# A shorter first block list, earlier padding rows and tile fetches three pairs apart in a mixture-of-experts decoder layer

## The chip, the cores and the metric

The kernel runs on one core of a Trainium2 chip. Its metric is the device time of one execution in microseconds (us); where several runs are timed, the median counts.

## The reference

One decoder layer on 16 sequences of 128 tokens with 256 features: a compressed self-attention, a grouped cross-attention, and a mixture of 32 experts. The change touches only what follows the routing of the last part:

```python
probs = softmax(x @ gate_weight.T)
top_vals, top_idx = top_k(probs, 8)
cum = cumsum(top_vals / sum(top_vals))
active = arange(8) < min(sum(cum < 0.8) + 1, 8)       # at most 8, here at most 7 are ever sent
rw = top_vals * active / sum(top_vals * active)
for e in range(32):                                    # every expert
    g, u = split(x @ gate_up[e].T, 2)
    out += (silu(g) * u) @ down[e].T * combine[:, e]
```

## The kernel before

**Two halves.** The first half goes over the 16 tiles of 128 tokens, one after the other: both attentions, the gate, and then GpSimd (POOL) writes each token's row seven times into a table `rows` in HBM, once for each of seven experts, at a place that belongs to that expert. The second half goes over blocks of 128 rows of `rows`, each block of one expert. There are `NBLK` = 144 blocks, taken as `NPAIR` = 72 pairs. The weights of all experts lie in SBUF.

**One pair q.** SyncE (SP) loads the two blocks of pair q (L322 and L323) into one of `FEED` = 4 buffers. TensorE (PE) transposes them (`T_`, L1262), multiplies by the first weights (`gu`, L1311), transposes (`hT_`, L1327) and multiplies by the second weights (`dn`, L1337). ScalarE (ACT) moves PE's results out of PSUM and takes the tanh; VectorE (DVE) works out the token numbers `dst` and the weights `w` (`meta`) and the gated product (`ab`); POOL writes the two results row by row into a second table `parts` (L441). In PE's program, turn q is `T_(q+2)`, `gu(q+1, 0)`, `hT_(q)`, `gu(q+1, 1)`, `dn(q)`, so the transposes of a pair stand two pairs ahead of its last product.

**What SP does in a pair.** SP's program is a plain list. Before it loads pair q it waits until pair q-4 has been transposed and DVE has its `w` and `dst`. Each load first reads the block's number from a table in SBUF, then issues one DMA of 148.5 KB. Behind the loads of a pair come the padding rows that stand for this pair in `PADS_SP`, and a finished tile's store, if one is due:

```python
for q in range(NPAIR):
    if 2 * q == NA:
        sp.wait_ge(S["lists"], 4)
        sp.wait_ge(S["padded"], 16 * NE)
        sp.wait_ge(S["dummy"], 16)
        ...
    if q >= FEED:
        sp.wait_ge(S["XT"], nth("XT", q - FEED))
        ...
    for j in range(2):
        ...
    pads(sp, PADS_SP.get(q, ()))
    if q - 11 in FETCH:
        store(FETCH[q - 11])
```

**Padding rows.** Each expert's last block is rarely full. `pads` writes a block of 128 empty rows (152 KB) behind the last row of an expert, again with a read of a table and one DMA (L236 and L237). ACT does this for experts 0 to 9 behind pairs 1 to 10, SP for experts 10 to 31. A block that may hold padding rows must not be loaded before all 32 have landed (`padded`).

**Two lists of blocks.** So that the second half can start while the last two tiles are still being routed, a first list of `NA` blocks is made from the counts after tile 13: only blocks that are already full. The second list holds the other `NLATE` blocks and is made during pairs 2 and 4. SP's wait for `padded` stands at the first pair of the second list.

**Adding up.** When all blocks with tokens of the first tiles are done, ACT fetches a tile's seven parts per token from `parts` (896 KB, L604) behind the pairs named in `FETCH`; DVE adds them behind the third and fourth pair after that (`first_sums`, two operations over 512 columns, L962 and L964; `other_sums`, three over 256, L971 to L975), and SP stores the tile behind the eleventh. `DONE` gives for each group of tiles the number of pairs that must have been written to `parts`; it is worked out from `NA`. Tiles 14 and 15 are fetched behind the last pair.

Of the kernel before, what the change touches and what calls it, by code (L numbers as in the profile page):

```python
# [25 lines left out]
NPAIR = NBLK // 2  # L26
EPOCH = (5, 10, 13, 15)
SEEN = EPOCH[2] + 1
NA = 52
NLATE = NBLK - NA  # L30
DUMMY = NE * (SLOTS + 1)
REG = SLOTS + 1
# [1 line left out]
PITCH = 304  # L34
NRING = 5
PADS_ACT = {q: (q - 1,) for q in range(1, 11)}
PADS_SP = {4: (10, 11), **{q: (q + 7,) for q in range(5, 25)}}
DONE = [(max(NA + NE, SENT * (last + 1) + NE) + 1) // 2 for last in EPOCH]
FETCH = {**{44 + 2 * b: b for b in range(6)}, **{57 + 2 * b: 6 + b for b in range(5)}, **{67 + 2 * b: 11 + b for b in range(3)}}
LATE = (2, 4)  # L40
FEED = 4
NDST = 8
# [34 lines left out]
def decoder_kernel(nc, x, xT, ctxT, maskT, wgu, wd, gateT, wtokv, wcompT, woutresT, wc2l, wqkv, gb, bout, bo,  # L77
# [4 lines left out]
    with ExitStack() as ctx:  # L82
# [151 lines left out]
        def pads(eng, experts):  # L234
            for n in experts:
                row = eng.value_load(tbl_i[0:1, 2 * NBLK + n:2 * NBLK + n + 1], min_val=0, max_val=NE * REG * P - P)  # L236
                eng.dma_start(rows[bass.ds(row, P), :], pad[:, :]).then_inc(S["padded"], 16)  # L237
# [11 lines left out]
        def _(sp):  # L249
# [47 lines left out]
            def store(b):  # L297
                sp.wait_ge(S["fadd"], nth("fadd", b))
                sp.dma_start(out[b], total[b % 4]).then_inc(S["out"][b % 4], 16)
# [9 lines left out]
# [3 lines that stand above are left out]
# [12 lines left out]
                if q == 4:  # L324
                    sp.wait_ge(S["lists"], 3)
# [3 lines that stand above are left out]
                    kept.append(FETCH[q - 11])  # L329
            for b in range(NB):  # L330
# [114 lines left out]
        def _(act):  # L445
# [149 lines left out]
            def fetch(b):  # L595
                epoch = sum(last < b for last in EPOCH)
                if b == 0 or EPOCH[epoch - 1] == b - 1:
                    for q in range(DONE[epoch] - FEED, DONE[epoch]):
                        stored(act, q)
                if 3 <= b < NB - 2:  # L600
                    act.wait_ge(S["fsum"], nth("fsum", b - 3, 4))
                elif b >= NB - 2:
                    act.wait_ge(S["Y"], nth("Y", NPAIR - 1))
                act.dma_start(fin[place(b)], parts[b * P * SENT:(b + 1) * P * SENT, :].rearrange("(p k) d -> p (k d)", k=SENT)).then_inc(S["fin"][place(b)], 16)  # L604

            tanh(0)
            for q in range(NPAIR):
# [8 lines left out]
                pads(act, PADS_ACT.get(q, ()))  # L616
                if q in FETCH:
                    fetch(FETCH[q])
            for b in range(NB - 2, NB):
# [3 lines left out]
        def _(dve):  # L623
# [217 lines left out]
            def chosen(n):  # L841
                v.tensor_scalar(ge[:, 0:n], iota_i[:, 0:n], excl[:, :], None, ALU.is_ge).then_inc(S["cums"], 1)

            def picked(n):
                v.tensor_scalar(pick[:, 0:n], oh[:, 0:n], ecol, None, ALU.mult).then_inc(S["pick"], 1)
                v.scalar_tensor_tensor(pick[:, n:2 * n], iota_i[:, 0:n], v2[:, :], oh[:, 0:n], ALU.add, ALU.mult).then_inc(S["pick"], 1)
# [21 lines left out]
            def la2(_):  # L868
# [4 lines left out]
                v.scalar_tensor_tensor(v2[:, :], old[:, :], eblk, excl[:, :], ALU.add, ALU.subtract).then_inc(S["cums"], 1)  # L873
                chosen(NA)
                dve.wait_ge(S["cums"], 4)
                v.scalar_tensor_tensor(oh[:, 0:NA], iota_i[:, 0:NA], incl[:, :], ge[:, 0:NA], ALU.is_lt, ALU.mult, accum_out=taken[:, :]).then_inc(S["cums"], 1)
                dve.wait_ge(S["cums"], 5)
                picked(NA)

# [31 lines left out]
            def late_list(q):  # L911
                if q == LATE[0]:
                    dve.wait_ge(S["cums"], 6)
                    dve.wait_ge(S["grp"], 13)
                    v.tensor_tensor(incl[:, :], excl[:, :], nmine[:, :], ALU.add).then_inc(S["cums"], 1)
                    v.scalar_tensor_tensor(v2[:, :], low[:, :], eblk, excl[:, :], ALU.add, ALU.subtract).then_inc(S["cums"], 1)
                    chosen(NLATE)
                    dve.wait_ge(S["cums"], 9)
                    v.scalar_tensor_tensor(oh[:, :], iota_i[:, 0:NLATE], incl[:, :], ge[:, :], ALU.is_lt, ALU.mult).then_inc(S["cums"], 1)
                    dve.wait_ge(S["cums"], 10)  # L920
                    picked(NLATE)
                elif q == LATE[1]:
                    dve.wait_ge(S["cums"], 11)
                    listed(NA, NLATE, found)
# [34 lines left out]
            def first_sums(b):  # L959
                f = fin[place(b)]  # L960
                dve.wait_ge(S["fin"][place(b)], 16 * (b // 3 + 1 if b < NB - 2 else 1))
                v.tensor_tensor(two_rows, f[:, 0:2 * D], f[:, 2 * D:4 * D], ALU.add).then_inc(S["fsum"], 1)  # L962
                dve.wait_ge(S["fsum"], nth("fsum", b, 1))
                v.tensor_tensor(two_rows, two_rows, f[:, 4 * D:6 * D], ALU.add).then_inc(S["fsum"], 1)  # L964
# [17 lines left out]
            for q in range(NPAIR):  # L982
# [5 lines left out]
                late_list(q)  # L988
                if q - 3 in FETCH:
                    first_sums(FETCH[q - 3])  # L990
# [443 lines left out]
```

## Time and profile before

| | |
|---|---|
| time, median of 3 runs | 627.08 us (626.16 to 628.66) |
| the profiled execution: its own time | 629.08 us |
| its span, first to last instruction | 627.2 us |
| mean granted TensorE clock | 0.946 of full speed |
| second half: first load issued, last product of pair 71 | 317.2 us, 607.5 us |

The profiled execution took 2.0 us longer than the median run, and 1.9 us of its time lie outside its span. All times below are from the start of the span.

### The profile page before, as it was taken

The numbers are of one execution on the slowest core, as the hardware profiler recorded it, in microseconds if no ns is written. First come the engines' busy times: TensorE is split into PE (matmuls) and PEld (weight loads), VectorE is DVE, ScalarE is ACT, GpSimd is POOL, SyncE is SP. The second block draws the span as 40 slices with busy tenths as digits, with TensorE's granted clock in tenths as the row PEclk, the third lists the DMA queues.
The fourth block names the chain that finished last, engine by engine and source line by source line (L and its number), as shares of the span: only waits on it lengthen the run. The fifth ranks groups of instructions, "written<-read, shape, count | busy, mean of one in ns | idle before, by whom it ended". The sixth has DMA issues, their size and how long they took to land.

```text
span 627.2 us, 13730 instructions
## 1 busy us (share of the span) xinstructions
PE 522.4 (83%) x3369; PEld 417.4 (67%) x3369; DVE 385.2 (61%) x1890; ACT 333.7 (53%) x837; POOL 336.0 (54%) x492
## 2 busy tenths in 40 slices
PE   4789989999999999988658698889988888879860
PEld 2667767777777767766547577767766777668740
DVE  4457767777766777775655253454443547776875
ACT  3477767767677767764414344455544544444530
POOL 3122367576666667665667554555544545555560
PEclk9999999999999999998859798999998988998995
DMA  6324357422222222111147576566444476977855
GB/s 193 127 77 136 97 163 211 145 79 88 79 83 86 86 96 86 62 70 71 61 148 219 190 235 189 185 179 190 106 134 128 152 247 214 318 227 232 254 165 190
DMA packets 52317, 94.04 MB, mean 150 GB/s; under 512 B 10022, under 2 KB 41422, under 8 KB 52050
## 3 DMA queue, kind: packets, MB, share of 16 engines
q1 hardware_dynamic: 36050, 44.70, 25.1%
q0 software_dynamic: 12288, 32.15, 13.6%
q10 hardware_dynamic: 3904, 16.31, 8.1%
q8 instruction: 32, 0.52, 0.3%
q14 instruction: 43, 0.35, 0.2%
HBM read 53.76 MB, written 43.54 MB: 155 GB/s over the span
## 4 chain that ended last, share of the span: by engine, by line
PE 53%; issue 14%; ACT 12%; DVE 7%; DMA 4%; SPq 4%; another core or an unknown queue 3%; POOL 2%; ACTq 0%; POOLq 0%; DVEq 0%
PE bank L1311 10%; PE bank L1337 6%; ACT KA L529 5%; PE bank L1163 4%; PE bank L1015 4%; PE bank L1170 3%; PE bank L1262 3%; ACT Q L452 3%; PE bank L1327 3%; PE bank L1185 3%; DMA pool_a<-rows 2%; PE bank L1190 2%; PE bank L1135 2%; SPq L322 2%
## 5 line engine op out<-in xcount | busy, mean ns | idle before, releaser
L441 POOL DMA_INDIRECT parts<-PT,dst_all x108 | 109.1, 1010 | 95.1 <-ACT PT L452 59.1
L1311 PE MATMUL bank<-wgu_sb,PT 128*128 x576 | 132.0, 355 | 8.4 <-issue 7.7
L431 POOL DMA_INDIRECT rows<-rowb,idx x112 | 110.7, 988 | 50.5 <-DVE rowb L828 24.3
L1311 PEld LDWEIGHTS bank<-wgu_sb,PT 128*128 128x128 f32 x576 | 97.0, 202 | 23.6 <-issue 22.4
L452 ACT ACTIVATE PT<-bank 128x512 f32<-128x512 f32 (+1 forms) x158 | 77.9, 513 | 55.3 <-PE bank L1337 25.6
L1337 PE MATMUL bank<-wd_sb,VC 96*128 x288 | 80.4, 403 | 22.6 <-ACT VC L452 12.9
L950 DVE SCALAR_TENSOR_TENSOR PT<-PT,bank 128x192 f32<-128x192 f32 x72 | 25.5, 354 | 114.8 <-ACT PT L581 65.5
L452 ACT ACTIVATE VC<-bank 96x256 f32<-96x256 f32 (+1 forms) x104 | 46.4, 446 | 65.7 <-PE bank L1327 24.3
L1337 PEld LDWEIGHTS bank<-wd_sb,VC 96*128 96x128 f32 x288 | 53.0, 197 | 34.4 <-issue 29.7
L541 ACT ACTIVATE PT<-bank 128x512 f32<-128x512 f32 x96 | 51.9, 600 | 14.2 <-PE bank L1170 14.2
L441 POOL DMA_INDIRECT parts<-wq_sb,dst_all x36 | 36.1, 1002 | 31.9 <-ACT wq_sb L452 21.6
L1262 PE MATMUL bank<-con,pool_a 128*128 128x128 f32 x288 | 47.4, 290 | 6.1 <-DMA pool_a<-rows 5.8
L581 ACT ACTIVATE PT<-bank 128x192 f32<-128x192 f32 x72 | 23.8, 330 | 48.6 <-PE bank L1311 31.4
L1262 PEld LDWEIGHTS bank<-con,pool_a 128*128 128x128 f32 x288 | 37.9, 150 | 16.2 <-DMA pool_a<-rows 9.1
L726 DVE TENSOR_REDUCE NM<-bank 128x4 f32<-128x512 f32 x64 | 41.1, 683 | 2.3 <-PE bank L1136 2.3
L956 DVE SCALAR_TENSOR_TENSOR PT<-PT,wsl,bank 128x96 f32<-128x96 f32 x144 | 38.8, 311 | 2.6
L529 ACT ACTIVATE KA<-bank,con 105x128 fp32r<-105x128 f32 x128 | 34.8, 383 | 5.5 <-issue 3.6
L1163 PE MATMUL bank<-causTr,nident 128*128 128x512 f32 x64 | 26.6, 416 | 12.5 <-ACT Q L452 12.5
L452 ACT ACTIVATE Q<-bank 96x512 fp32r<-96x512 f32 (+1 forms) x48 | 34.9, 727 | 3.3 <-PE bank L1150 2.1
L1327 PE MATMUL bank<-con,PT 128*96 128x128 f32 x144 | 29.2, 286 | 6.0 <-DVE PT L956 5.8
L934 DVE SCALAR_TENSOR_TENSOR con<-cob,tbl_f,pool_a 128x32 f32<-128x32 f32 x144 | 30.1, 247 | 0.0
L1135 PE MATMUL bank<-KA,Q 97*128 97x512 f32 x64 | 29.2, 467 | 0.6 <-ACT Q L452 0.3
(256 smaller groups left out, 1112.0 us busy)
## 6 DMA issues: line engine op xcount, KB each, us to landing
pool_a<-rows SPq DMA_DIRECT2D x144, 148.5 KB
wgu_sb<-wgu_d SPq DMA_DIRECT2D x8, 768.0 KB
pool_a<-parts ACTq DMA_DIRECT2D x5, 896.0 KB
KA<-parts ACTq DMA_DIRECT2D x5, 896.0 KB
Q<-parts ACTq DMA_DIRECT2D x4, 896.0 KB
rows<-pad SPq DMA_DIRECT2D x23, 152.0 KB, 1.8
wd_sb<-wd_d SPq DMA_DIRECT2D x2, 1536.0 KB
pool_a<-x_d SPq DMA_DIRECT2D x16, 128.0 KB, 2.0
```

Source lines behind the costliest of these rows:

```text
L431: gp.indirect_dma_start(out=rows, out_offset=bass.IndirectOffsetOnAxis(ap=idx[b % 2][:, k:k + 1], axis=0), in_=rowb[b % 2][:, :], in_offse ...
L441: gp.indirect_dma_start(out=parts, out_offset=bass.IndirectOffsetOnAxis(ap=dst[q % NDST][:, j:j + 1], axis=0), in_=yb[q % FEED][:, j, :], ...
L452: return ac.activation(o, i, ACT.Copy)
L529: last = ac.activation(KA[b % 2][0:MR, g, :], o[0:MR, hf * P:(hf + 1) * P], ACT.Copy, scale=own8[0:MR, g:g + 1])
L541: ac.activation(PT[:, i, :, :].rearrange("p h n -> p (h n)"), ring_bank(f"s{i}", b)[:, :], ACT.Exp, scale=float(HD) ** -0.5).then_inc(S["e ...
L726: last = v.tensor_reduce(NM[:, 2 + pair, at:at + HG], scores.rearrange("p (g m) -> p g m", g=HG), AX, ALU.max, negate=True)
L1135: t.matmul(o[:, :], queries(b, 1, pair), keys.rearrange("p g m -> p (g m)"), start=True, stop=False)
L1163: t.matmul(o[:, :].rearrange("p (a n) -> p a n", n=H), nident[:, :], later.unsqueeze(1).to_broadcast([P, 2 * HG, H]), start=True, stop=False)
L1262: last = t.transpose(XT_PS[q % 2][:, j * D + k * P:j * D + (k + 1) * P], xblk[q % FEED][:, j, k * P:(k + 1) * P], ident)
L1311: last = t.matmul(GU_PS[q % 2][:, j * 2 * NI:(j + 1) * 2 * NI], xTb[q % 2][:, j, k * P:(k + 1) * P], wgu_sb[:, k, one_of(expert[i]), :].sq ...
L1327: last = t.transpose(HT_PS[q % 2][0:NI, j * P:(j + 1) * P], hv[q % 2][:, j, :], ident)
L1337: last = t.matmul(Y_PS[q % 2][:, j * D:(j + 1) * D], hTb[q % 2][:, j, :], wd_sb[:, one_of(expert[2 * q + j]), :].squeeze(1), start=True, s ...
```

## The change

Only four constants at the head of the program differ.

- `NA` goes from 52 to 44: the second list, and with it SP's wait for `padded`, starts at pair 22 instead of 26. The instructions that make the two lists work on 44 and 100 columns instead of 52 and 92. The first number in `DONE` goes from 42 to 38; the others (55, 65, 72) stay.
- `PADS_SP`: the same 22 padding blocks of SP now stand two behind each of pairs 4 to 7 and one behind each of pairs 8 to 21. Before, two stood behind pair 4 and one behind each of pairs 5 to 24.
- `FETCH`: tiles 0 to 5 are fetched behind pairs 40, 43, 46, 49, 52 and 55 instead of 44, 46, 48, 50, 52 and 54. Tiles 6 to 10 (pairs 57 to 65) and 11 to 13 (67 to 71) stay. The sums on DVE and the stores on SP move with them.

```diff
-NA = 52
+NA = 44
...
-PADS_SP = {4: (10, 11), **{q: (q + 7,) for q in range(5, 25)}}
+PADS_SP = {**{q: (2 * q + 2, 2 * q + 3) for q in range(4, 8)}, **{q: (q + 10,) for q in range(8, 22)}}
 DONE = [(max(NA + NE, SENT * (last + 1) + NE) + 1) // 2 for last in EPOCH]
-FETCH = {**{44 + 2 * b: b for b in range(6)}, **{57 + 2 * b: 6 + b for b in range(5)}, **{67 + 2 * b: 11 + b for b in range(3)}}
+FETCH = {**{40 + 3 * b: b for b in range(6)}, **{57 + 2 * b: 6 + b for b in range(5)}, **{67 + 2 * b: 11 + b for b in range(3)}}
```

On SP, from the second load of pair 5 to the first of pair 6, there stood before one padding block (a read of the table, three register instructions, one DMA):

```order
L323 DMA pool_a<-rows 128x297
L236 TENSOR_LOAD tbl_i
L236 ISA x2
L237 ISA
L237 DMA rows<-pad 128x304
L322 TENSOR_LOAD tbl_i [waits s_dst,s_w,s_XT]
```

At the same place there now stand two:

```order
L323 DMA pool_a<-rows 128x297
L236 TENSOR_LOAD tbl_i
L236 ISA x2
L237 ISA
L237 DMA rows<-pad 128x304
L236 TENSOR_LOAD tbl_i
L236 ISA x2
L237 ISA
L237 DMA rows<-pad 128x304
L322 TENSOR_LOAD tbl_i [waits s_dst,s_w,s_XT]
```

By pair 8 SP has issued three padding blocks more than before, and it keeps that lead up to pair 21.

On SP, at the end of the padding rows, the last one stood behind pair 24, and the two loads of pair 25 stood between it and the wait for all padding rows (`s_padded`):

```order
L237 DMA rows<-pad 128x304
L322 TENSOR_LOAD tbl_i [waits s_dst,s_w,s_XT]
L322 ISA x2
L323 ISA
L323 DMA pool_a<-rows 128x297
L322 TENSOR_LOAD tbl_i
L322 ISA x2
L323 ISA
L323 DMA pool_a<-rows 128x297
L322 TENSOR_LOAD tbl_i [waits s_sc1,s_XT,s_sc0,s_w,s_dummy,s_dst,s_padded,s_lists]
```

Now the last one stands behind pair 21 and the wait follows it directly, ahead of the first load of pair 22:

```order
L237 ISA
L237 DMA rows<-pad 128x304
L322 TENSOR_LOAD tbl_i [waits s_sc1,s_XT,s_sc0,s_w,s_dummy,s_dst,s_padded,s_lists]
L322 ISA x2
L323 ISA
L323 DMA pool_a<-rows 128x297
```

Nothing is issued any more between the last padding block and the wait for it.

On ACT, ahead of the fetch of tile 1 (`KA<-parts`), one more pair's instructions now stand:

```order
 L581 ACTIVATE PT<-bank 128x192
-L452 ACTIVATE PT<-bank 128x512
+L452 ACTIVATE PT<-bank 128x512 x2
+L452 ACTIVATE VC<-bank 96x256
+L581 ACTIVATE PT<-bank 128x192
+L452 ACTIVATE wq_sb<-bank 128x512
 L604 DMA KA<-parts 128x1792
```

The fetches keep their order and their number; only the pairs between them differ.

## Rows read from the trace of the kernel before

**Rows 1.** The page's part 1: busy us (share of the span) and instructions.

```profile
PE 522.4 (83%) x3369; PEld 417.4 (67%) x3369; DVE 385.2 (61%) x1890; ACT 333.7 (53%) x837; POOL 336.0 (54%) x492
```

**Rows 2.** Stretches, line 1337 alone: length, PE and PEld busy (x), clock, DMA share, GB/s.

```profile
384.90:421.50 36.60, 10.52 (x40) 7.05 (x40) 1.00 0.59 180
421.50:477.00 55.50, 16.94 (x64) 11.21 (x64) 1.00 0.51 144
477.00:502.90 25.90, 7.41 (x24) 4.78 (x25) 0.93 0.47 139
502.90:563.00 60.10, 16.68 (x60) 11.10 (x60) 0.94 0.80 255
563.00:607.40 44.40, 13.67 (x48) 9.05 (x48) 0.93 0.72 226
```

**Rows 3.** Waits of SP's queue, 329 to 422 us: total us, times, longest.

```profile
SPq L322 <- PE bank L1262: 0.2, 1, 0.2
```

**Rows 4.** Waits of SP's queue, 422 to 605 us.

```profile
SPq L319 <- DVE dst_all L945: 21.9, 17, 2.7
```

**Rows 5.** Timeline of SP, 317 to 325.5 us: start, length, instructions merged.

```profile
317.21 8.14 SPq L323 DMA_DIRECT2D pool_a<-rows  x8
```

**Rows 6.** Timeline of SP, 334 to 425 us: loads (L323) and padding (L237) issued.

```profile
334.67 1.50 SPq L323 DMA_DIRECT2D pool_a<-rows  x2
...
385.33 0.35 SPq L237 DMA_DIRECT2D rows<-pad  x1
386.52 1.45 SPq L323 DMA_DIRECT2D pool_a<-rows  x2
...
410.17 0.35 SPq L237 DMA_DIRECT2D rows<-pad  x1
411.70 1.42 SPq L323 DMA_DIRECT2D pool_a<-rows  x2
...
419.54 5.43 SPq L323 DMA_DIRECT2D pool_a<-rows  x5
```

**Rows 7.** DMA issues: count, KB each, us from issue to landing.

```profile
rows<-pad SPq DMA_DIRECT2D x23, 152.0 KB, 1.8
pool_a<-xT_d SPq DMA_DIRECT2D x16, 128.0 KB, 2.4
```

**Rows 8.** Timeline of PE's weight loads, 380 to 433 us: the transposes `T_`.

```profile
380.88 0.42 PEld L1262 LDWEIGHTS bank<-con,pool_a 128*128 128x128 f32 x4 [2.39 <-DMA pool_a<-rows]
...
411.52 0.58 PEld L1262 LDWEIGHTS bank<-con,pool_a 128*128 128x128 f32 x4
...
418.82 0.42 PEld L1262 LDWEIGHTS bank<-con,pool_a 128*128 128x128 f32 x4 [0.22 <-DMA pool_a<-rows]
422.61 0.42 PEld L1262 LDWEIGHTS bank<-con,pool_a 128*128 128x128 f32 x4 [0.37 <-DMA pool_a<-rows]
...
429.26 0.58 PEld L1262 LDWEIGHTS bank<-con,pool_a 128*128 128x128 f32 x4
432.35 0.58 PEld L1262 LDWEIGHTS bank<-con,pool_a 128*128 128x128 f32 x4
```

**Rows 9.** Timeline of PE's weight loads, 532 to 549 us: the transposes `T_`.

```profile
532.32 0.57 PEld L1262 LDWEIGHTS bank<-con,pool_a 128*128 128x128 f32 x4
536.12 0.42 PEld L1262 LDWEIGHTS bank<-con,pool_a 128*128 128x128 f32 x4 [0.63 <-DMA pool_a<-rows]
...
544.84 0.42 PEld L1262 LDWEIGHTS bank<-con,pool_a 128*128 128x128 f32 x4 [1.70 <-DMA pool_a<-rows]
548.41 0.58 PEld L1262 LDWEIGHTS bank<-con,pool_a 128*128 128x128 f32 x4
```

**Rows 10.** Lines 962 and 973, sums on DVE: ns min/median/max, first and last start.

```profile
L962 DVE TENSOR_TENSOR NM<-KA x5: 684/684/694, 525.5 to 613.4; 128x512 f32<-128x512 f32 x5
L973 DVE TENSOR_TENSOR wo_sb<-wo_sb,KA x3: 424/425/425, 530.5 to 615.4; 128x256 f32<-128x256 f32 x3
```

**Rows 11.** The chain that ended last, from 600 us: start, us, what.

```profile
614.74 4.56 DMA wgu_sb<-parts
```

## Prediction, made before the changed kernel ran

> **What bounds the kernel now.** I read the page first. No engine is full: PE, the busiest, works 83% of the span [rows 1]. So the second half has to be read turn by turn. Each pair has four instructions on line 1337, so the count in brackets divided by four gives the pairs of a stretch [rows 2]: from 384.9 to 421.5 us 10 pairs took 3.66 us each, then 16 pairs 3.47 us, 6 pairs 4.32 us, 15 pairs 4.01 us and 12 pairs 3.70 us. The reader is to see that no stretch runs at one fixed pace, and that the one with the early fetches (502.9 to 563) moves the most data, 255 GB/s, and is slower than the one before the fetches with 144 GB/s. The 4.32 us stand in a stretch with neither padding nor fetches, so part of all this is short halts that this change does not touch.
>
> Next I looked at who waits for what around the padding rows. From 329 to 422 us, the time in which SP issues its padding, SP waited for others once, for 0.2 us [rows 3]. It was working through its list all the time. After that it waits: 21.9 us in 17 waits for DVE's `dst` [rows 4]. So up to pair 25 SP is its own bound. What it needs for one item shows where nothing disturbs it: eight loads in 8.14 us, from the first issue to the end of the eighth [rows 5], which with 0.35 us for one DMA instruction [rows 6] is (8.14 - 0.35) / 7 = 1.11 us an item. Over the long run it is more: from the first load of pair 5 at 334.67 to the first of pair 25 at 419.54 [rows 6] there are 40 loads and 20 padding blocks, 84.87 us / 60 = 1.41 us an item, 4.2 us a pair. Undisturbed, PE needs about 3.09 us for a pair (429.26 to 432.35) [rows 8]. A pair with one padding block is therefore SP's to set the pace, one without is not.
>
> Whether PE feels it shows in the transposes, which wait for a load. Pair 0's are the first on line 1262, so I count from there. Pair 14's waited 2.39 us, pair 24's 0.22 and pair 25's 0.37 us [rows 8]: from pair 22 to 25 the loads land just in time, and SP has next to nothing in reserve.
>
> **The padding, part by part.** The number of SP's items does not change, only their order. By pair 22, SP has issued 22 padding blocks where it had issued 19. Three items at 1.11 to 1.41 us are 3.3 to 4.2 us; I take 3.6, nearer to the undisturbed figure, since the loads around pair 22 ran near it.
>
> The wait for all padding moves from pair 26, two loads behind the last padding block, to pair 22, directly behind it. The trace has no such wait that took time, so I price it from both sides. Today a load is issued 1.19 us (385.33 to 386.52) to 1.53 us (410.17 to 411.70) after the padding block ahead of it [rows 6]. With the wait it is the landing of that block, 1.8 us [rows 7], and then the table's read and the issue, 1.11 - 0.35 = 0.76 us: 2.56 us, so about 1.2 us more. The lower bound is nothing, if the block lands while SP is still on its way; the upper takes the 2.4 us of a load of 128 KB [rows 7]: 3.16 - 1.19 = 2.0 us. Queued behind the wait are the loads of pair 22 and all later ones, and behind them PE.
>
> The Trainium skill (DMA: Bandwidth & Descriptors, Anatomy of one DMA) gives a fixed cost of about 2.0 us and bytes over 436 GB/s, fitted on GpSimd's path; as an estimate from it a padding block would land after 2.36 us and the wait would cost 1.8 us instead of 1.2. The 1.8 us landing in the row decides here.
>
> What comes off: at pair 22 SP has perhaps 0.3 us in reserve (0 to 0.5, as pair 22's own transposes show no wait). And once the padding is out, SP needs two items a pair, 2.2 to 2.8 us, less than PE. So PE is free to run at its own pace from pair 22 on, where it was held before: pair 22 to pair 27 took 429.26 - 411.52 = 17.74 us [rows 8]. At 3.09 us a pair it would take 15.45 us and give back 2.3 us; at the 3.47 us that the stretch after it really kept, 0.4 us. I take 1.5 us. Sum of the padding: 3.6 + 1.2 - 0.3 - 1.5 = **+3.0 us**, bounds 3.3 + 0 - 0.5 - 2.3 = +0.5 and 4.2 + 2.0 - 0 - 0.4 = +5.8. Nothing behind pair 27 gives this back: there PE is on the path, and the last two tiles' fetch, at 614.74 [rows 11], waits for the last pair.
>
> **The lists.** Some sixteen DVE instructions get 8 columns fewer or more. 256 columns cost 0.684 - 0.424 = 0.26 us [rows 10], so 8 cost 0.008 us, in all 0.1 us, in turns in which DVE idles. Nothing.
>
> **The fetches.** Count and size stay: one issue on ACT, five sums on DVE (2 x 0.69 + 3 x 0.42 = 2.6 us [rows 10]) and one store on SP for each tile, all in the same order. Their gain can only be what the crowd costs. It shows at pairs 54 to 58: the transposes waited 0.63 and 1.70 us for loads, and four pairs took 548.41 - 532.32 = 16.09 us [rows 9] instead of 4 x 3.09 = 12.36, so 3.7 us too much. With three pairs between fetches SP waits for `dst` behind DVE's sums less often, and fewer loads share the queues with a fetch. But tiles 4 to 7 are then fetched behind pairs 52, 55, 57 and 59: from pair 55 on they stand as dense as before. I take about half, **-1.7 us**, with bounds of -3.7 us and, if pair 55's wait of 0.63 us comes once more where tiles 5 and 6 are now closer, +0.7 us. The earlier first fetches cost nothing: at 139 GB/s [rows 2] the transfers there have room.
>
> **Sum.** 629.08 + 3.0 - 1.7 = 630.4 us on the profiled execution. That one took 2.0 us longer than the median of the runs, so as a median **628.4 us**, 0.2% above 627.08. About 0.5%, 3.1 us, is what a measurement of this kernel can tell from no change.
>
> **Rivals.**
> - *SP's issue time does not count.* Then the padding costs nothing and the fetches' -1.7 us remain: 625.4 us, no change that can be told. For it speaks that the transposes before pair 24 rarely show a wait; against it that SP waits for nobody for 90 us [rows 3]. The Trainium skill (DMA: Bandwidth & Descriptors, Issuing engines are not separate DMA queues) has this rule: starting a DMA takes a sequencer little time beside the DMA itself. By that rule, the trace disagrees: with its table read an item takes 1.11 us, beside 1.8 us for the landing. Chance 0.15.
> - *PE does not make up the lost time: slower.* If the halts of PE, ACT and DVE go on from pair 22 to 27 as they do later, SP's delay stays whole: +5.8 us with the fetches' -1.7 us is +4.1, 631.2 us. It decides, with the wait at its 2.0 us, from the point where less than 0.5 of the 2.3 us comes back: 3.6 + 2.0 - 0.3 - 0.5 - 1.7 = 3.1. For it speak the 3.47 us a pair of the next stretch [rows 2]. Chance 0.22.
> - *The crowd was the larger cost: faster.* If the 12 pairs from 44 to 55 fall from 4.01 to the 3.47 us of the stretch without fetches [rows 2], that is -6.5 us, with the padding -3.5 us: 623.6 us. Against it: only 2.3 us of waits for loads are seen there [rows 9], and the later fetches stay as dense. Chance 0.15.
>
> **The numbers.** The forecast has the remaining 0.48. With the first rival, no change that can be told has 0.63; slower 0.22; faster 0.15. The bounds of the two sums together give +0.5 - 3.7 = -3.2 and +5.8 + 0.7 = +6.5 us, 623.9 to 633.6 us; I give 623.9 to 633.0 us, which takes in the centres of all rivals but the fast one. The forecast's own range is 626 to 630.5 us.
>
> **What the profile would show.** The first load of pair 22 is issued 2.5 us or so behind the last padding block, with a wait of SP for it; pair 22's transposes start at about 416.0 us and pair 27's at 432.3; pairs 22 to 27 run below 3.4 us each; SP waits less for `dst`, and the transposes of pairs 55 and 57 wait less than 2.3 us together; the last product of pair 71 comes some 1.3 us later, and what follows it is as long as before. It is wrong if pair 27 comes no later than before (SP was not the bound), if PE loses its clock in a long wait early on, or if one of the halts that no wait explains falls away or comes anew; each of those is worth as much as the whole forecast.

## The result

The changed kernel took 632.04 us as a median of 34 runs, the kernel before 627.12 us of 34: ratio 1.0089, 95% interval 1.0066 to 1.0112, slower by 0.9%. On a second chip, in the control further down, the ratio was 1.0049 (1.0016 to 1.0083). The forecast was 628.4 us, no change that can be told; what came is the rival that PE does not make up the lost time, forecast at 631.2 us with a chance of 0.22. The profiled execution took 632.13 us with a span of 630.3 us, 3.1 us more than the profile before. The ratios are of fast executions alone; the profiles of the runs with 19 and with all padding blocks on ACT, further down, are of slow ones.

Busy time is the same to within 4 us on every engine [rows 1], so nothing was added; work stands later. Page of the changed kernel, part 1:

```profile
PE 525.9 (83%) x3369; PEld 417.5 (66%) x3369; DVE 384.4 (61%) x1890; ACT 333.4 (53%) x837; POOL 335.7 (53%) x492
```

The stretches of [rows 2] again, line 1337 alone, of the changed kernel (length, PE busy with the count, granted clock, DMA share, GB/s; count / 4 = pairs):

```profile
384.90:421.50 36.60, 10.08 (x40) 0.95 0.57 171
421.50:477.00 55.50, 15.79 (x58) 0.94 0.44 123
477.00:502.90 25.90, 7.54 (x29) 1.00 0.66 204
502.90:563.00 60.10, 17.39 (x64) 0.97 0.75 233
563.00:607.40 44.40, 12.32 (x44) 0.96 0.71 225
```

The reader is to see where pairs were lost: from 421.5 to 477 us, where all padding is already out, a pair takes 55.5 / 14.5 = 3.83 us instead of 3.47, at a granted clock of 0.94 instead of 1.00. The next stretch gained, 3.57 instead of 4.32, and the one with the early fetches went from 4.01 to 3.76 us a pair; the last one lost again, 4.04 instead of 3.70. So the two profiles differ in more places than the change touches.

Waits of SP's queue in the changed kernel, first 329 to 422 us, then 422 to 608 us [rows 3, 4]:

```profile
SPq L319 <- DVE dst_all L945: 1.2, 1, 1.2
SPq L319 <- DMA rows<-pad: 0.8, 1, 0.8
```

```profile
SPq L319 <- DVE dst_all L945: 31.7, 20, 3.6
```

The wait for the padding is there and short, 0.8 us. Waits for `dst` grew from 21.9 to 31.7 us where the forecast had them fall: SP, once rid of the padding, is further ahead and waits longer. That costs PE nothing that shows: behind 422 us its waits for loads sum to 0.5 us, 1.3 before.

Timeline of SP in the changed kernel around pair 22 (L237 padding, L323 loads; start, length):

```profile
404.88 1.45 SPq L323 DMA_DIRECT2D pool_a<-rows  x2
407.09 0.35 SPq L237 DMA_DIRECT2D rows<-pad  x1
410.08 4.96 SPq L323 DMA_DIRECT2D pool_a<-rows  x5
```

Its chain that ended last names both transfers, the last padding block and the load behind it, and the last tiles' fetch, 3.1 us later than in [rows 11] (start, us):

```profile
407.09 2.19 DMA rows<-pad
411.19 2.83 DMA pool_a<-rows
...
617.86 4.58 DMA wgu_sb<-parts
```

And PE's transposes there, pairs 20 to 27 [rows 8]:

```profile
404.52 0.42 PEld L1262 LDWEIGHTS bank<-con,pool_a 128*128 128x128 f32 x4 [0.66 <-DMA pool_a<-rows]
408.36 0.42 PEld L1262 LDWEIGHTS bank<-con,pool_a 128*128 128x128 f32 x4 [0.47 <-DMA pool_a<-rows]
414.06 0.71 PEld L1262 LDWEIGHTS bank<-con,pool_a 128*128 128x128 f32 x4 [2.40 <-DMA pool_a<-rows]
418.42 0.58 PEld L1262 LDWEIGHTS bank<-con,pool_a 128*128 128x128 f32 x4
...
433.91 0.58 PEld L1262 LDWEIGHTS bank<-con,pool_a 128*128 128x128 f32 x4
```

Pair 22's transposes wait 2.40 us and start 2.5 us later than before (414.06 against 411.52), but pair 27's start 4.65 us later (433.91 against 429.26). Between the two no transpose waits for a load, and still PE needs 19.85 us where it had needed 17.74. The lost time grows, where the forecast let 1.5 us of it come back.

Two things stand in that stretch. The first is the granted clock. Line 1262 alone, from pair 22's transposes to pair 27's, before and after, and then a part of it (length, PE busy, clock, DMA share, GB/s):

```profile
411.52:429.26 17.74, 3.15 (x20) 1.00 0.62 183
```

```profile
414.06:433.91 19.85, 3.52 (x20) 0.91 0.51 148
414.00:417.50 3.50, 1.11 (x4) 0.51 0.69 207
```

Behind the wait of 2.40 us PE ran at the lower of its two levels, 1.2 GHz, from 414.0 to 417.5 us, and pair 22's turn took 4.36 us. In the control further down it stayed at 2.4 GHz behind a wait of 1.59 us, and the same turn took 3.46. So the sign "if PE loses its clock in a long wait" came, though at pair 22 and not early on, and is worth some 0.9 us here, an estimate from those two turns. The second is a halt in front of a second product (L1337), here and in the control's profile of the changed kernel:

```profile
433.17 1.13 PE L1337 MATMUL bank<-wd_sb,VC 96*128 x4 [2.23 <-issue]
```

```profile
429.68 1.13 PE L1337 MATMUL bank<-wd_sb,VC 96*128 x4 [1.42 <-ACT VC L452]
```

ACT had stood idle before it handed PE its input; what held ACT the traces do not show.

The whole padding stretch has one number: PE's idle time in front of its transposes until a load landed, 331 to 440 us (total us, times, longest). In the kernel before, and in the changed kernel:

```profile
PE bank L1262 <- DMA pool_a<-rows: 2.0, 1, 2.0
```

```profile
PE bank L1262 <- DMA pool_a<-rows: 6.2, 6, 2.0
```

From one wait to six. They stand at pairs 6 to 22, so loads come late long before the wait at pair 22. But a wait is not yet a loss: pair 18's transposes came only 0.1 us later than before, and then pair 20's 1.5 us (404.52 against 403.06) and pair 22's 2.5 us. Pair 18's, before and after:

```profile
396.11 0.57 PEld L1262 LDWEIGHTS bank<-con,pool_a 128*128 128x128 f32 x4
```

```profile
396.19 0.58 PEld L1262 LDWEIGHTS bank<-con,pool_a 128*128 128x128 f32 x4
```

### The profile page after: what moved, and what is told of

Its sections match the earlier page's. It is cut to its first block, busy times and chain, and to the rows that moved or that the text cites. A ratio compares the mean times of both kernels' runs of the same rounds, so it can differ in the third digit from the quotient of the medians.

```text
span 630.3 us, 13730 instructions
## 1 busy us (share of the span) xinstructions
PE 525.9 (83%) x3369; PEld 417.5 (66%) x3369; DVE 384.4 (61%) x1890; ACT 333.4 (53%) x837; POOL 335.7 (53%) x492
## 4 chain that ended last, share of the span: by engine, by line
PE 51%; issue 12%; ACT 12%; SPq 11%; DVE 5%; DMA 4%; another core or an unknown queue 2%; POOL 2%; POOLq 0%; ACTq 0%; DVEq 0%
PE bank L1311 10%; PE bank L1337 6%; ACT KA L529 5%; SPq L322 4%; PE bank L1163 4%; PE bank L1015 4%; PE bank L1170 3%; SPq L323 3%; PE bank L1262 3%; ACT Q L452 3%; PE bank L1185 3%; PE bank L1327 2%; DMA pool_a<-rows 2%; PE bank L1135 2%
## 5 line engine op out<-in xcount | busy, mean ns | idle before, releaser
L1311 PE MATMUL bank<-wgu_sb,PT 128*128 x576 | 134.2, 359 | 10.1 <-issue 8.6
L1337 PE MATMUL bank<-wd_sb,VC 96*128 x288 | 79.7, 400 | 16.1 <-issue 10.4
L1337 PEld LDWEIGHTS bank<-wd_sb,VC 96*128 96x128 f32 x288 | 52.7, 197 | 28.0 <-issue 23.1
```

What stands on the lines that cost most here:

```text
L1311: last = t.matmul(GU_PS[q % 2][:, j * 2 * NI:(j + 1) * 2 * NI], xTb[q % 2][:, j, k * P:(k + 1) * P], wgu_sb[:, k, one_of(expert[i]), :].sq ...
L1337: last = t.matmul(Y_PS[q % 2][:, j * D:(j + 1) * D], hTb[q % 2][:, j, :], wd_sb[:, one_of(expert[2 * q + j]), :].squeeze(1), start=True, s ...
```

## Experiments

The runs were taken on four chips, each against the kernel before on its own chip, where that took 616 to 628 us; so only ratios are compared. "Before again", "changed again", "the same with the new fetches" and "19 on ACT" share one chip; "padding alone", "order without the wait", "wait without burst" and "before, 21 on ACT" another; "doubles spread", "the same again" and "all on ACT" a third; "15 on ACT" the fourth. "Pairs 0 to 26" is the time from the first product (line 1337) of pair 0 to that of pair 26 in the run's one profile; "waits" is the row just shown. The kernel before had 103.6 us and 2.0 us, the changed kernel 109.7 and 6.2. Either number is of one execution, and not all of it is the padding's: pair 6 or 7 took 7.1 to 12.0 us, from its transposes to the next pair's, in every one of the 14 profiles, also with no padding on SP.

| run | SP's blocks ahead of pair 22 | wait at pair | early fetches | pairs 0 to 26, us | waits, us | ratio (95%) |
|---|---|---|---|---|---|---|
| before again | 19 | 26 | from 44, by 2 | 102.4 | 1.4 | 0.9995 (0.9956 to 1.0033) |
| changed again | 22 | 22 | from 40, by 3 | 106.4 | 5.8 | 1.0049 (1.0016 to 1.0083) |
| padding alone | 22 | 22 | from 44, by 2 | 111.8 | 5.4 | 1.0003 (0.9969 to 1.0037) |
| order without the wait | 22 | 26 | from 44, by 2 | 107.1 | 5.6 | 1.0016 (0.9975 to 1.0057) |
| wait without burst | 19 | 22 | from 44, by 2 | 99.8 | 2.2 | 1.0050 (1.0018 to 1.0083) |
| the same with the new fetches | 19 | 22 | from 40, by 3 | 103.8 | 4.2 | 0.9994 (0.9957 to 1.0032) |
| changed, doubles spread | 22 | 22 | from 40, by 3 | 109.6 | 5.7 | 1.0062 (1.0016 to 1.0107) |
| changed, 15 on ACT | 17 | 22 | from 40, by 3 | 102.6 | 1.8 | 1.0012 (0.9973 to 1.0052) |
| changed, 19 on ACT | 13 | 22 | from 40, by 3 | 111.4 | 7.0 | 1.0041 (1.0006 to 1.0076) |
| before, 21 on ACT | 9 | 26 | from 44, by 2 | 97.0 | 0.4 | 0.9899 (0.9858 to 0.9939) |
| the same again | 9 | 26 | from 44, by 2 | 97.7 | 1.0 | 0.9912 (0.9875 to 0.9949) |
| before, all on ACT | 0 | 26 | from 44, by 2 | 112.0 | 7.3 | 1.0081 (1.0044 to 1.0117) |

**The control.** The kernel before and the changed kernel on one chip, each with a profile.

> The kernel before once more, as a control with a profile on the chip of this call: ratio 1.000. Its stretch from the first product of pair 0 to that of pair 26 took 103.6 us in the profile before; with the same order of work it should be within 3 us of that, apart from the short halts.

> The changed kernel once more, beside the others: ratio 1.006 to 1.011 if its loss does not depend on the chip. Theory 1 (padding): the first product of pair 26 comes 4 to 8 us later behind that of pair 0 than in the control, and most of it is still there at pair 71. Theory 2 (fetches): the stretch from pair 40 to 71 is longer than in the control by 3 us or more.

First products of pairs 0 and 26, kernel before again, then changed kernel again:

```profile
329.65 0.60 PE L1337 MATMUL bank<-wd_sb,VC 96*128 x2
...
432.05 0.60 PE L1337 MATMUL bank<-wd_sb,VC 96*128 x2
```

```profile
330.15 0.60 PE L1337 MATMUL bank<-wd_sb,VC 96*128 x2
...
436.55 0.60 PE L1337 MATMUL bank<-wd_sb,VC 96*128 x2
```

The changed kernel is 4.5 us behind at pair 26, of which 0.5 was there at pair 0; it ends with a span of 616.6 against 612.1 us, again 4.5. From pair 40 to 71 the two differ by 0.3 us (111.4 and 111.1). On this chip the profiles, one execution each, fit the first theory: the loss is there by pair 26 and stays. On the first chip the same stretch lost 6.1 us, and 3.0 us came back behind pair 26, of which 1.8 between the products of pairs 26 and 40, ahead of the first fetch.

**The padding alone, and the order alone.** Against the changed kernel, the first run has the fetches of the kernel before; the second also its list:

```
-FETCH = {**{40 + 3 * b: b for b in range(6)}, ...
+FETCH = {**{44 + 2 * b: b for b in range(6)}, ...
```

```
-NA = 44
+NA = 52
```

> The first list of 44 blocks and the new order of the padding rows, with the fetches of the kernel before (44, 46, ... 54). Theory 1, that all of the loss is the padding: 5 to 6 us slower than before, ratio 1.008 to 1.010, and the fetch spacing is worth nothing. Theory 2, that the padding costs what the forecast's sum gave, 3.0 us: ratio 1.005, and then the spacing of the fetches cost some 2.5 us where a gain of 1.7 was expected. In the profile, theory 1 wants pair 27's transposes some 5 us later than before and a last product of pair 71 as much later; theory 2 wants 3 us.

> Only the order of SP's padding rows is the changed kernel's; the list stays at 52 blocks, so the wait for all padding stays at pair 26, and the fetches stay. If SP's three extra items by pair 22 are the loss, they are given back by pair 25, where both orders have issued the same number of items: ratio 1.000, at most 1.002. If the burst of two padding blocks a pair at pairs 4 to 7 costs PE waits that nothing makes up later, it is 1 to 3 us slower, ratio 1.002 to 1.005. If the wait is the whole loss: ratio 1.000.

Neither time can be told from no change, so neither theory of the first is met by its ratio. The profiles are clearer: 111.8 and 107.1 us for pairs 0 to 26, and in both the many waits for loads. Order without the wait:

```profile
PE bank L1262 <- DMA pool_a<-rows: 5.6, 6, 1.6
```

So the order alone makes the loads late and the wait is not needed for it. About half of the lateness was given back: counted from the first product of pair 0, pair 22's transposes came 2.3 us later than in the kernel before, pair 27's 1.2 us, and the product of pair 26, which stands behind pair 28's transposes, 3.5 us again. Why the totals did not follow is open. Short halts of 1 to 3 us come at other pairs in each execution, and the profile of the padding alone was one of its longer runs (622.87 us, median 618.18); but by its interval the padding alone is at most 0.4% slower, so it does not by itself show the loss of the changed kernel.

**The wait without the burst.**

```
+NA = 44
+PADS_ACT = {q: (q - 1,) for q in range(1, 14)}
+PADS_SP = {4: (13, 14), **{q: (q + 10,) for q in range(5, 22)}}
```

> List of 44 blocks, so the wait for all padding stands at pair 22, but three of SP's padding blocks are issued by ACT (13 instead of 10), so that SP has issued 19 of them by pair 22 as in the kernel before; the fetches stay. If the wait behind the last padding block is the loss: 1.2 to 2.0 us slower, ratio 1.002 to 1.003. If SP's three items are: ratio 1.000 or below, since SP has three items fewer in all (3.3 us) from pair 22 on. If ACT's three more issues count, as much as with the wait, and PE's pairs 11 to 13 are the slow ones.

> The run with the wait but without the burst (13 padding blocks on ACT, 19 on SP, one a pair), now with the changed kernel's fetches, and nothing else changed against it. That run stood at 1.005 [1.002, 1.008]. Theory 1, fetches worth nothing or a gain: 1.000 to 1.005. Theory 2, that they cost 5 us: 1.010 to 1.014.

With 19 blocks ahead of pair 22 the waits for loads are 2.2 us, as before the change, and 4.2 us with the new fetches, 2.4 of them at pair 22; SP's wait for the padding is 0.9 us in both. The ratio of 1.0050 is more than a wait of that length explains, and its profile was the shortest of its 12 runs (616.21 us), so it is no witness for the rest. With the new fetches the ratio was 0.9994. That pair of runs says the spacing gains 0.6%, the other pair (padding alone 1.0003, changed kernel 1.0049) that it costs 0.5%; each difference is uncertain by about 0.5%, and in each the two runs are of different chips.

**Where the doubles stand.**

```
+PADS_SP = {q: tuple(10 + n for n, at in enumerate(sorted([*range(4, 22), 4, 9, 14, 19])) if at == q) for q in range(4, 22)}
```

> The changed kernel, with SP's 22 padding blocks still out by pair 21 and the wait at pair 22, but the four pairs that carry two of them are 4, 9, 14 and 19 instead of 4 to 7. If the loss comes from where the doubles stand (SP had some of its slowest turns at pairs 5 to 8, and PE waited there for loads), PE waits for loads between 331 and 440 us fall from the 5.8 to 6.2 us of the changed kernel to 3 us or less, and the run is within 0.2% of the kernel before. If only the number of SP's items in front of pair 22 counts, PE waits 5 to 6 us as in the changed kernel, and the ratio is 1.004 to 1.009 again.

```profile
PE bank L1262 <- DMA pool_a<-rows: 5.7, 5, 2.1
```

The place makes no difference to the sum: 5.7 us of waits, 109.6 us, ratio 1.0062. It moves the waits, whose first now stands at 381.8 us (pair 14) and not at 343.6 us (pair 6). What counts for PE's waits is that SP has 22 blocks to issue ahead of pair 22; the list and the wait at pair 22 are the same in both runs.

**Less on SP.** The kernel before, its list and fetches kept, with blocks moved to ACT:

```
+PADS_ACT = {q: (q - 1,) for q in range(1, 22)}
+PADS_SP = {q: (19 + q // 2,) for q in range(4, 25, 2)}
```

> The kernel before with 21 padding blocks on ACT (pairs 1 to 21) and 11 on SP (every second pair from 4 to 24); list, wait and fetches as before. If SP's items set the pace up to pair 25, eleven items less (11 x 1.11 to 1.41 = 12 to 15 us of SP) let PE run its pairs 5 to 25 at the 3.47 us of the stretch after them: 2 to 5 us faster, ratio 0.992 to 0.997. If SP's issue time does not count: ratio 1.000. If an issue on ACT holds its copies up by as much as it holds SP up: slower, up to 1.005.

> The kernel before with 21 padding blocks on ACT and 11 on SP once more, for a narrower interval: 0.986 to 0.994. Theory 1 (SP's items hold PE up until pair 26) wants PE waits for loads below 1 us between 331 and 440 us again, and 3 to 6 us less than the control from pair 0 to pair 26; if the first result was chance, the ratio is 0.996 to 1.004.

The same row of both runs:

```profile
PE bank L1262 <- DMA pool_a<-rows: 0.4, 1, 0.4
```

```profile
PE bank L1262 <- DMA pool_a<-rows: 1.0, 2, 0.8
```

This is the version that beats both kernels, on two chips, by 0.9 to 1.0%. Pairs 0 to 26 take 97.0 and 97.7 us. So in the kernel before, too, SP's items hold PE up. The gain came although SP waited 3.6 and 3.0 us for the last padding block at pair 26.

**All on ACT, and the change with 19 and 15 on ACT.**

```
+PADS_ACT = {**{q: (2 * q - 2, 2 * q - 1) for q in range(1, 10)}, **{q: (q + 8,) for q in range(10, 24)}}
+PADS_SP = {}
```

```
+PADS_ACT = {q: (q - 1,) for q in range(1, 20)}
+PADS_SP = {4: (19, 20), **{q: (21 + n,) for n, q in enumerate((5, 7, 8, 10, 11, 13, 14, 16, 17, 19, 20))}}
```

```
+PADS_ACT = {q: (q - 1,) for q in range(1, 16)}
+PADS_SP = {q: (q + 11,) for q in range(4, 21)}
```

> The kernel before (list of 52, wait at pair 26, its fetches) with all 32 padding blocks on ACT, two a pair from 1 to 9 and one a pair to 23, and none on SP. If SP's items were the only thing that held PE up before pair 26, PE waits for loads of 0.5 us or less and a time as with half of them on ACT, ratio 0.985 to 0.993. If an issue on ACT costs a pair as much as one on SP, pairs 1 to 9 are the slow ones, and the gain of 0.990 is gone: 0.997 to 1.003.

> The changed kernel (list of 44 blocks, fetches from pair 40, three apart) with the padding spread: 19 blocks on ACT, 13 on SP, one a pair. Theory 1, that SP's padding items in front of pair 22 are the loss and the fetches are not: faster than before, ratio 0.988 to 0.995, as much as the kernel before gained from moving eleven blocks to ACT (0.990). Theory 2, that the fetches cost 5 us: 0.995 to 1.000.

> The changed kernel (list of 44, wait at pair 22, fetches from pair 40 three apart) with 15 padding blocks on ACT, the last behind pair 15, and 17 on SP, one a pair from 4 to 20: no padding block comes late, and SP issues two items fewer in front of pair 22 than the kernel before in place of three more. If SP's items in front of pair 22 are the loss of the change and the fetches' spacing is worth next to nothing: PE waits for loads of 1 to 3 us between 331 and 440 us, pair 0 to 26 in 97 to 101 us, ratio 0.990 to 0.998. If the fetches or the wait directly behind the last block cost 3 us of their own: 1.000 to 1.006, as the run with 19 blocks on ACT, whose last block came too late.

SP's wait for the padding, 329 to 422 us, with all on ACT and then with 19:

```profile
SPq L319 <- DMA rows<-pad: 11.8, 1, 11.8
```

```profile
SPq L319 <- DMA rows<-pad: 8.6, 1, 8.6
```

ACT issues a block behind its copies of that pair, in PE's time, while SP issues loads several pairs ahead. With 19 on ACT the last was issued at 406.43 us and the load of pair 22 could only follow at 409.03; PE stood 7.42 us in front of pair 22's transposes:

```profile
406.43 0.34 ACTq L237 DMA_DIRECT2D rows<-pad  x1
```

```profile
409.03 16.18 SPq L323 DMA_DIRECT2D pool_a<-rows  x12
```

```profile
412.75 0.72 PEld L1262 LDWEIGHTS bank<-con,pool_a 128*128 128x128 f32 x4 [7.42 <-DMA pool_a<-rows]
```

That is not the fetches' doing. With ACT's last block at pair 15 the late block is gone:

```profile
PE bank L1262 <- DMA pool_a<-rows: 1.8, 2, 1.2
```

and the ratio is 1.0012: no loss that can be told, with the change's list and its fetches, but not the gain that was expected (0.990 to 0.998). Pairs 0 to 26 took 102.6 us, as in the control; with 17 blocks on SP the loads were nearly all on time, and pair 12 alone took 6.4 us, of which a wait for a load is 1.2 us.

**The ratios together.** With the change's list and fetches, 22 blocks on SP gave 1.0089, 1.0049 and 1.0062, and 19 and 17 blocks 0.9994 and 1.0012 (the run with 13 had the late block). With the fetches of the kernel before, 22 blocks gave 1.0003 and 1.0016. So the loss of the changed kernel went away with fewer blocks on SP, as far as intervals that partly overlap can tell; but no run shows that the blocks cost that much without the new fetches, and the cause is settled no further than that.

## Why the forecast was off, step by step

- **SP is its own bound up to pair 25: right.** In the two runs with 9 blocks ahead of pair 22, 0.9 to 1.0% fell away; in the five with 22 and the wait or order of the change, PE waited 5.4 to 6.2 us for loads, against 1.4 and 2.0 in the kernel before. The rival that SP's issue time does not count falls. The Trainium skill (DMA: Bandwidth & Descriptors, Issuing engines are not separate DMA queues) calls the time that a sequencer takes to start a DMA usually small beside the DMA itself, and the only thing that a second issuing engine saves. By that rule, the runs agree with the second half (the gain came from ACT's sequencer taking items off SP's) and not with "small".
- **Three items and the wait, +4.5 us at pair 22: half of it on the first chip, near it in the control.** The forecast had pair 22's transposes at 416.0 us; they came at 414.06. Counted from the first product of pair 0, pair 22's transposes started 2.3 us later in the changed kernel's profile (82.98 against 80.64) and 4.0 us in the control (82.16 against 78.21). The wait cost SP 0.8, 1.1, 1.5 and 1.6 us in the four runs with 22 blocks and the list of 44; 1.2 was taken. The load came 2.99 us behind the last block, 2.5 expected. PE's waits for loads begin at pair 6 and not, as the forecast had it, at pair 22.
- **PE makes up 1.5 us: this step failed.** From pair 22's to pair 27's transposes PE took 20.07 and 18.33 us (both profiles of the changed kernel, by the first transpose itself), 22.69 and 18.82 (padding alone, doubles spread); the two profiles of the kernel before took 17.74 and 17.66. With 22 blocks and the wait nothing came back; 0.7 to 5 us more went. With no recovery the padding's sum is 3.0 + 1.5 = 4.5 us, and at pair 27 both profiles are near it: 4.67 and 4.61 us later, counted from pair 0. On the first chip that is partly luck: 2.3 us were there at pair 22, and 2.3 more came behind it. The error was to take 3.09 us a pair as PE's pace once the loads are early. PE does reach it, 3.04 us at several pairs, but the two profiles of the changed kernel have pairs of 4.4 to 5.5 us among these, from the lower clock and the halts shown above. Why the halts come is open. The wait at pair 22 alone does not bring them: the two runs with it and 19 blocks took 17.07 and 17.03 us, so some 0.7 us did come back there, and the run with 22 blocks and no wait took 16.67.
- **The fetches, -1.7 us: not settled.** From pair 27's transposes to the last product the changed kernel took 1.6 us less than before on the first chip and 0.3 less in the control. PE's waits for loads from pair 40 on were 1.3 and 1.2 us in the kernel before, 0.5 and 1.2 in the changed one, so 0.8 us at most of that is a crowd that was cleared, and 0.4 of the 1.6 came ahead of the first fetch, by the product of pair 40; the forecast had sized the crowd at 3.7 us, by what four pairs took beyond PE's best pace, the same error as in the step above. The ratios leave anything between a gain and a loss of some 0.5%.
- **Less waiting for `dst`: wrong,** 31.7 instead of 21.9 us. **Pairs 55 and 57: right,** their transposes waited less than 2.3 us together (PE's waits for loads from pair 40 to 71 sum to 0.5 us). **The tail: right,** 19.7 and 19.8 us behind the last product; that product came 3.1 us later (610.56 against 607.49), where 1.3 was expected.
- The parts as measured give 629.08 + 4.7 - 1.6 = 632.2 us, for 632.13 profiled. They add up because both come from the same two profiles, cut at pair 27; between, the lateness swung by more than either part: counted as above, pair 35's transposes came 8.8 us later than before and pair 50's 2.7 us.

## What to carry to other kernels

When a queue's engine issues without waiting for anyone and its loads land just in time, count its items up to each deadline: three more ahead of pair 22 raised PE's waits for loads from 1.4 to 4.2 us to 5.4 to 6.2 us, wherever they stood, and ten fewer gave 1%. Read the time beside the waits: with the old fetches those three cost none that could be told. Do not book a recovery from the best pace that a stretch shows; book it from what the stretch after it really kept, or leave it out. And when moving items to another engine, compare when that engine reaches them with when they are needed: the last block on ACT, 8.6 and 11.8 us late for SP's load, cost more than the blocks moved had saved.

## What was not expected of the hardware

SP's item takes longer than its parts. Line 237 on SP in the changed kernel, 329 to 352 us (ns min/median/max, first and last start):

```profile
L237 SPq FUSED_REGOPS  x7: 13/43/687, 330.9 to 348.5; - x7
L237 SPq MOVE rows<-pad x7: 3/29/363, 331.6 to 349.2; - x7
L237 SPq DMA_DIRECT2D rows<-pad x7: 20/343/705, 331.6 to 349.2; - x7
```

A register instruction of 13 to 43 ns takes up to 687 ns now and then, with nothing waited for. Such stretched instructions, and gaps of up to 0.7 us between two of them, are what the traces show between the 1.11 us of an undisturbed item and the 1.41 us of the long run. SP's slowest turns were the same in both kernels, at 345 to 353 us; here the double block of the changed kernel, and the loads before and behind it:

```profile
344.29 2.06 SPq L323 DMA_DIRECT2D pool_a<-rows  x2
349.21 3.26 SPq L237 DMA_DIRECT2D rows<-pad  x2
353.33 1.63 SPq L323 DMA_DIRECT2D pool_a<-rows  x2
```

What delays them is open. The chips differ as well: the kernel before had medians from 616.4 to 627.9 us on them.
